# The work ahead of the first attention scores, written out per engine, with four banks for the first value projections

### What is the reference?

```python
B, N, D, NUM_HEADS, DIM_HEAD = 8, 512, 128, 16, 64

def attention(x, ln_gamma, ln_beta, w_qkv, w_out):
    xn = layernorm(x) * ln_gamma + ln_beta
    q, k, v = heads(xn @ w_qkv)                      # 16 heads of 64
    q, k = rope(q), rope(k)                          # all tokens but the first
    attn = softmax(q @ k.T * SCALE)
    return merge_heads(attn @ v) @ w_out

x = x + layernorm(attention(layernorm(x), ...))
x = x + layernorm(ffn(layernorm(x), ...))            # 8 experts, each token takes one
```

### What does the change do?

The loop now starts at pair 0 on every engine but for the bookkeeping, and the rounds -4 to -1 are replaced by a straight list of operations per engine. In it the transpose of the second batch's x comes after the projections of pairs 0 and 1 instead of before all of them. The eight value groups go to four banks in turn (the two halves of st_ps, o_ps, out_ps), not all to scr0. The maxima of pair 0 alternate between mx_ps and st_ps. The swap of pair 0 waits for two of its rope products, not four, and VectorE makes those two first. The roundings of the later weight chunks move behind the first value copies on ScalarE and behind the first rope sum on GpSimd.

```diff
--- before.py
+++ after.py
@@ -78,9 +78,8 @@
 
 def v_groups(n):
 
-    early = {-3: (0, 1), -2: (2, 3, 4), -1: (5, 6, 7)}
     if n < 0:
-        return early.get(n, ())
+        return tuple(range(8)) if n == -1 else ()
     return (n + 8,) if n + 8 < PAIRS else ()
 
 
@@ -247,6 +246,7 @@
         scr0, scr1, o_ps, out_ps = bank
         h_ps = (mx_ps, st_ps)
         z_ps = o_ps[:, 0:D]
+        first_v = (st_ps[:, 0, :], st_ps[:, 1, :], o_ps[:, :], out_ps[:, :])
 
         s_const = sem("s_const")
         s_wqk = [sem(f"s_wqk{i}") for i in range(4)]
@@ -402,7 +402,7 @@
                     sp.dma_start(rden[halves(h), :], rden_row[h:h + 1, :].to_broadcast([DH, N])).then_inc(rden_in, 16)
 
             def swap(j):
-                sp.wait_ge(rope_read, 4 * j + 4)
+                sp.wait_ge(rope_read, 4 * j + 4 if j else 2)
                 ge(sp, rope_added, j)
                 for q in range(4):
                     to, fr = q * HALF, (q ^ 1) * HALF
@@ -452,7 +452,10 @@
                 ge(sp, f_r1, t - NW + 1)
                 sp.dma_start(w1st[:, t % NW, :], w1x[bass.ds(e, 1)].rearrange("o p c -> p (o c)")).then_inc(f_w1[t % NW], 16)
 
-            for n in range(FIRST_PAIR, LAST_PAIR):
+            for j in range(LEAD):
+                swap(j)
+
+            for n in range(LAST_PAIR):
                 b, q = n // NP, n % NP
                 m = n - 2
                 if q == 1 and 0 <= n and b + 2 < B:
@@ -551,14 +554,6 @@
                 g.tensor_tensor(wv_all[:, 1, cols], wv_land[:, cols], wv_all[:, 0, cols].bitcast(F32),
                                 ALU.subtract).then_inc(s_vlo, 1)
 
-            low_weights(0)
-            low_x(0)
-            low_wv(0)
-            low_wv(1)
-            rstd_x(1)
-            for c in range(1, 4):
-                low_weights(c)
-
             def add_rope(j):
                 pool.wait_ge(swap_in, 64 * (j + 1))
                 ge(pool, lo_done, j - 1)
@@ -624,7 +619,21 @@
                                          in_=ores[:, before, :], in_offset=None, bounds_check=B * N - 1,
                                          oob_is_err=False).then_inc(f_out[before], 16)
 
-            for n in range(FIRST_PAIR, LAST_PAIR):
+            low_weights(0)
+            low_x(0)
+            low_wv(0)
+            low_wv(1)
+            rstd_x(1)
+            low_weights(1)
+            pool.wait_ge(rope_read, 4)
+            add_rope(0)
+            low_x(1)
+            low_weights(2)
+            low_weights(3)
+            add_rope(1)
+            add_rope(2)
+
+            for n in range(LAST_PAIR):
                 b, q = n // NP, n % NP
                 if 0 <= n - 1 < PAIRS:
                     add_probs(n - 1, 1)
@@ -690,7 +699,8 @@
                 act.wait_ge(v_proj, G + 1)
                 b, half, t = G // 8, G % 8 // KT, G % KT
                 ge(act, av_done, NP * (b - 1))
-                a.activation(vals[:, b % 2, t, half * N:(half + 1) * N], scr0[:, :], ACT.Copy).then_inc(v_read, 1)
+                ps = first_v[G % 4] if G < 8 else scr0[:, :]
+                a.activation(vals[:, b % 2, t, half * N:(half + 1) * N], ps, ACT.Copy).then_inc(v_read, 1)
 
             def copy_o(n):
                 act.wait_ge(av_done, n + 1)
@@ -786,11 +796,23 @@
             high_x(0)
             high_wv(0)
             high_wv(1)
+            high_weights(1)
+            for G in range(4):
+                copy_v(G)
             norm_x(1)
-            for c in range(1, 4):
-                high_weights(c)
-
-            for n in range(FIRST_PAIR, LAST_PAIR):
+            copy_v(4)
+            copy_v(5)
+            round_qk(0)
+            turn_x(1)
+            copy_v(6)
+            high_x(1)
+            copy_v(7)
+            high_weights(2)
+            high_weights(3)
+            lay_max(0)
+            round_qk(1)
+
+            for n in range(LAST_PAIR):
                 b, q = n // NP, n % NP
                 live = 0 <= n < PAIRS
                 if live:
@@ -886,7 +908,8 @@
                 dve.wait_ge(max_mm, 4 * j + qt + 1)
                 if qt == 0:
                     ge(dve, t_done, j - 1)
-                v.tensor_reduce(mxp[:, j % 2, qt, 0:P:DH], mx_ps[:, :, :], AX.X, ALU.max).then_inc(max_read, 1)
+                ps = st_ps if j == 0 and qt % 2 else mx_ps
+                v.tensor_reduce(mxp[:, j % 2, qt, 0:P:DH], ps[:, :, :], AX.X, ALU.max).then_inc(max_read, 1)
 
             def recip(m):
                 dve.wait_ge(den8_in, 16 * (m + 1))
@@ -1005,7 +1028,23 @@
             dve.wait_ge(s_gconst, 2)
             v.tensor_tensor(tri[:, :, :], over(iota8[:, :], E), under(iota8[:, :], E), ALU.is_ge)
 
-            for n in range(FIRST_PAIR, LAST_PAIR):
+            for i, (t, ps) in enumerate(((1, scr1), (0, scr0))):
+                dve.wait_ge(qk_proj, i + 1)
+                v.tensor_tensor(rope_s[:, t, :], ps[:, :], cs[:, 1, :], ALU.mult).then_inc(rope_read, 1)
+            for t, ps in ((1, scr1), (0, scr0)):
+                v.tensor_tensor(rope_c[:, 0, t, :], ps[:, :], cs[:, 0, :], ALU.mult).then_inc(rope_read, 1)
+            rope_products(1, 1)
+            rope_products(1, 0)
+            for qt in range(KT):
+                maxima(0, qt)
+            low_qk(0)
+            maxima(1, 0)
+            rope_products(2, 1)
+            rope_products(2, 0)
+            maxima(1, 1)
+            maxima(1, 2)
+
+            for n in range(LAST_PAIR):
                 b, q = n // NP, n % NP
                 for kt in range(KT):
                     if max_of(KT * n + kt):
@@ -1091,9 +1130,10 @@
 
             def max_scores(j, qt):
                 pe.wait_ge(hi_done, j + 1)
-                ge(pe, max_read, 4 * j + qt)
+                ge(pe, max_read, 4 * j + qt - (j == 0))
+                ps = st_ps if j == 0 and qt % 2 else mx_ps
                 for h in range(2):
-                    ins = t_.matmul(mx_ps[:, h, :], qk_hi[halves(h), j % 3, 0, qt * P:(qt + 1) * P], qk_hi[halves(h), j % 3, 1, :],
+                    ins = t_.matmul(ps[:, h, :], qk_hi[halves(h), j % 3, 0, qt * P:(qt + 1) * P], qk_hi[halves(h), j % 3, 1, :],
                                     start=True, stop=True)
                 ins.then_inc(max_mm, 1)
 
@@ -1227,7 +1267,51 @@
             pe.wait_ge(s_wo, 16)
             pe.wait_ge(s_cts, 16)
 
-            for n in range(FIRST_PAIR, LAST_PAIR):
+            def first_values(G):
+                pe.wait_ge(s_vlo, G // KT + 1)
+                ge(pe, v_read, G - 3)
+                t, cols = G % KT, slice(G // KT * N, (G // KT + 1) * N)
+                toks = slice(t * P, (t + 1) * P)
+                t_.matmul(first_v[G % 4], xt_hi[:, 0, toks], wv_all[:, 1, cols], start=True, stop=False)
+                t_.matmul(first_v[G % 4], xt_lo[:, 0, toks], wv_all[:, 0, cols], start=False, stop=False)
+                t_.matmul(first_v[G % 4], xt_hi[:, 0, toks], wv_all[:, 0, cols], start=False, stop=True).then_inc(v_proj, 1)
+
+            pe.wait_ge(p_lo, 1)
+            pe.wait_ge(s_wlo, 1)
+            project(scr1, 0, 1)
+            project(scr0, 0, 0)
+            for G in range(4):
+                first_values(G)
+            pe.wait_ge(rope_read, 4)
+            project(scr1, 1, 1)
+            project(scr0, 1, 0)
+            first_values(4)
+            first_values(5)
+            pe.wait_ge(rope_read, 6)
+            turn_x(1)
+            max_scores(0, 0)
+            pe.wait_ge(v_read, 6)
+            max_scores(0, 1)
+            first_values(6)
+            max_scores(0, 2)
+            first_values(7)
+            max_scores(0, 3)
+            pe.wait_ge(max_read, 4)
+            pe.wait_ge(p_xt, 2)
+            for k in range(KT):
+                ins = t_.transpose(scr1[:, k * P:(k + 1) * P], mxp[:, 0, k, :], ident[:, :])
+            ins.then_inc(t_done, 1)
+            max_scores(1, 0)
+            pe.wait_ge(mask_done, 1)
+            pe.wait_ge(rope_read, 8)
+            pe.wait_ge(s_wlo, 2)
+            project(scr1, 2, 1)
+            project(scr0, 2, 0)
+            max_scores(1, 1)
+            max_scores(1, 2)
+            pe.wait_ge(v_read, 8)
+
+            for n in range(LAST_PAIR):
                 for kt in range(KT):
                     s = KT * n + kt
                     if 0 <= n < PAIRS:
```

### What does the profiler show before the change?

One profiled execution on the slowest core, in us unless ns is written; L12 is line 12 of the kernel. 1 busy time (PEld: TensorE's weight loads), 2 busy tenths in 40 slices (PEclk: granted clock), 3 DMA queues, 4 the chain that ended last, 5 costly groups with the idle time before them and its releaser, 6 DMA issues.

```text
span 1130.4 us, 18998 instructions
## 1 busy us (share of the span) xinstructions
PE 1038.0 (92%) x6037; PEld 570.7 (50%) x6037; DVE 719.2 (64%) x1297; ACT 605.3 (54%) x958; POOL 708.8 (63%) x514
## 2 busy tenths in 40 slices
PE   2699999999999999999999999999999997877495
PEld 1355555555545554545455554454455443367495
DVE  2466666676767586667666766676667788135574
ACT  3156555665556645664566457645665444446263
POOL 6246656676577657765777567855675566346364
PEclk9699999999999999999999999999999999989698
DMA  4222223222332223222322232223222321374573
GB/s 130 44 48 58 58 58 77 59 58 58 77 86 58 56 60 96 58 58 54 99 50 58 67 96 58 58 58 85 68 59 57 87 77 39 101 214 128 180 222 94
DMA packets 79823, 90.68 MB, mean 80 GB/s; under 512 B 36442, under 2 KB 54878, under 8 KB 79728
## 3 DMA queue, kind: packets, MB, share of 16 engines
q1 hardware_dynamic: 76432, 81.01, 28.7%
q0 software_dynamic: 3296, 8.46, 2.0%
HBM read 44.83 MB, written 11.49 MB: 50 GB/s over the span
## 4 chain that ended last, share of the span: by engine, by line
PE 72%; POOL 7%; ACT 6%; issue 5%; SPq 4%; DVE 3%; DMA 2%; POOLq 0%; DVEq 0%; ACTq 0%
PE bank L1136 19%; PE st_ps L1119 8%; PE bank L1151 5%; PE bank L1160 5%; PE mx_ps L1096 5%; PE st_ps L1123 4%; PE st_ps L1121 4%; PE st_ps L1125 4%; PE bank L1062 2%; PE bank L1064 2%; PE bank L1063 2%; PE bank L1088 2%; POOL rows L610 2%; ACT probs L721 2%; PE bank L1108 2%
## 5 line engine op out<-in xcount | busy, mean ns | idle before, releaser
L889 DVE TENSOR_REDUCE mxp<-mx_ps 128x2 f32<-128x1024 f32 x256 | 313.0, 1223 | 262.5 <-PE mx_ps L1096 262.2
L570 POOL TENSOR_TENSOR psums<-probs 128x1024 f32<-128x1024 f32 x128 | 308.0, 2406 | 207.2 <-PE bank L1151 178.5
L721 ACT ACTIVATE probs<-st_ps 128x1024 f32<-128x1024 f32 x256 | 261.7, 1022 | 279.1 <-PE st_ps L1125 279.0
L1136 PE MATMUL bank<-probs,vals 128*64 128x512 f32 x1024 | 250.8, 611 | 0.0
L565 POOL TENSOR_TENSOR qk<-rope_c,rope_w 128x1024 f32<-128x1024 f32 x64 | 152.5, 2382 | 27.1 <-DMA rope_w<-rope_s 27.0
L1119 PE MATMUL st_ps<-qk_hi,qk_lo 64*128 64x512 f32 x512 | 128.0, 497 | 9.6 <-ACT probs L721 9.6
L1119 PEld LDWEIGHTS st_ps<-qk_hi,qk_lo 64*128 64x128 f32 x512 | 47.8, 183 | 150.8 <-issue 135.7
L577 POOL TENSOR_TENSOR onorm<-osb,rden 128x512 f32<-128x512 f32 x64 | 82.7, 1292 | 62.1 <-PE bank L1160 62.1
L1136 PEld LDWEIGHTS bank<-probs,vals 128*64 128x64 f32 x1024 | 62.6, 137 | 111.5 <-issue 107.1
L1096 PE MATMUL mx_ps<-qk_hi 64*128 64x512 f32 x512 | 103.2, 399 | 13.9 <-DVE mxp L889 10.1
L876 DVE TENSOR_TENSOR rope_s<-bank,cs 128x512 f32<-128x512 f32 x128 | 87.8, 686 | 41.7 <-PE bank L1064 41.6
(11 more groups left out here) (160 smaller groups left out, 1460.5 us busy)
## 6 DMA issues: line engine op xcount, KB each, us to landing
rope_w<-rope_s SPq DMA_DIRECT2D x256, 128.0 KB, 2.4
rden<-rden_row SPq DMA_DIRECT2D x128, 128.0 KB, 2.9
vals<-in_w1x SPq DMA_DIRECT2D x39, 259.0 KB, 3.0
rows_in<-rows SPq DMA_DIRECT2D x39, 194.0 KB, 2.9
xraw<-in_x SPq DMA_DIRECT2D x8, 256.0 KB, 3.0
xq<-in_x SPq DMA_DIRECT2D x8, 256.0 KB, 3.0
w2s<-in_w2t SPq DMA_DIRECT2D x8, 256.0 KB, 3.3
rows<-fill SPq DMA_DIRECT2D x9, 194.0 KB, 2.4
```

The lines of the kernel that those rows point to most:

```text
L570: g.tensor_tensor(psums[:, half, :, :], probs[:, n % 2, 2 * half, :, :], probs[:, n % 2, 2 * half + 1, :, :], ALU.add).then_inc(pool_sum, 1)
L721: a.activation(probs[:, n % 2, kt, :, :], st_ps[:, :, :], ACT.Exp, scale=SCALE).then_inc(exp_done, 1)
L889: v.tensor_reduce(mxp[:, j % 2, qt, 0:P:DH], mx_ps[:, :, :], AX.X, ALU.max).then_inc(max_read, 1)
L1136: ins = t_.matmul(o_ps[halves(h), :], vals[:, b % 2, kt, c0:c0 + DH], probs[:, n % 2, kt, h, :], start=(kt == 0), stop=(kt == KT - 1))
```

### What were the times without the change?

| | |
|---|---|
| measured, median of 3 | 1134.5 us (1133.16 to 1137.84) |
| profiled execution | 1132.13 us, span 1130.4 us |
| TensorE busy | 1038.0 us, 92% |
| VectorE busy | 719.2 us, 64% |
| GpSimd busy | 708.8 us, 63% |
| ScalarE busy | 605.3 us, 54% |
| one maximum on VectorE (mxp<-mx_ps) | 1223 ns |
| one rope sum on GpSimd (qk<-rope_c,rope_w) | 2382 ns |
| one rope product on VectorE (rope_s, rope_c) | 686 and 680 ns |

### What was expected?

TensorE was taken to bound the kernel from 69.2 us, so what counts is how early that stretch begins. 7 + 8 - 2 = 13 us gained gave 1121 us, with a range of 1116 to 1126.

### Did it help?

New time over old: 0.988, so faster.

The changed kernel takes 1121.03 us, the kernel before in the same comparison 1134.12 us: 13.1 us less, a ratio of 0.988 with a 95% interval of 0.9867 to 0.9892. The profiled execution of the changed kernel has a span of 1118.8 us, against 1130.4 us before.

A forecast was written before the change was run, and what follows sets the result against it.

The forecast's parts named there:

- the pairs themselves would not change: Main loop from 69.2 us: TensorE sets the time, busy 26.10 of 26.10 us, and the change leaves that code alone.
- The lag of 0.3 us in each of the 64 pairs: Pairs start with another lag between engines, each waiting 0.3 us on VectorE: 1141 us; chance of slower 0.02.
- the first projection would start at some 14.2 us, 7 us earlier: Kernel start: with the second batch's transpose moved behind, the first projection no longer starts at 21.20 us; 7 us gained.
- the load of the output weights: Start: next wait ahead of the first projection, issued at 5.75 us with 8.4 us to landing, some 14.2 us.
- the path from the first projection to the first exponential: Before the pairs: products, swap, rope sum, four maxima, negated maxima, pair 1's rope sum; about 31 us, 8 us less.
- some 2 us would be given back in the first live pair: First live pair: pair 2's rope sum comes only 5 us before its maxima are asked for, costing some 2 us.
- The three terms of the prediction, 7, 8 and 2 us: 7 us from the earlier first projection, 8 from the shorter path to the first exponential, 2 given back.

### Why was the prediction right, and where its steps were not?

**The main cause.** The kernel is 13.1 us faster because the pairs, which TensorE fills almost without a gap (820.69 us busy of 826.27), begin 13.6 us earlier (55.53 instead of 69.15 us). Two parts of the change bring most of it. With the second batch's transpose moved behind the first projections alone, the kernel before took 1128.05 us instead of 1134.66, and the pairs began 6.2 us earlier. With the first value projections in four banks alone it took 1128.96 us, and they began 4.8 us earlier. With both it took 1122.49 us, and they began 10.8 us earlier. The other 2.8 us come with the rest of the written-out list, and only with its second bank for the maxima (with one bank the pairs began at 59.98 us, later than the 58.37 us of the kernel before with both parts). With the transpose alone put back in front in the changed kernel, the time was 1128.79 us and the pairs began at 63.49 us.

**That the pairs themselves would not change** was right. From the point where the pairs run on and for 826 us, TensorE is busy for 820.69 us in both kernels, and these stretches are 826.25 and 826.27 us long. The lag of 0.3 us in each of the 64 pairs, named as the way to end slower, did not come.

**That the first projection would start at some 14.2 us, 7 us earlier,** was right in size: 14.05 us, 7.15 us earlier. The wait that ends last there is another than the one named. The prediction named the load of the output weights. The trace names the small affinity table that is issued right behind it, at 6.56 us, and lands 7.3 us later, only some 0.1 us behind the weights.

**That the path from the first projection to the first exponential would fall from 38.9 to about 31 us** was right in its sum: it is 31.46 us (45.51 minus 14.05). The path that it added up was not the one that the kernel takes. It put the four maxima and the negated maxima in front of pair 1's rope sum. In the trace that sum does not wait for them: the four maxima run from 26.22 to 30.84 us and the negated maxima from 31.59 to 32.19, while the sum runs from 33.66 to 36.00 us and waits for GpSimd's roundings. The chain goes over the last value group, its copy and the weight roundings. The prediction did name the roundings in front of that sum, but not that they alone would set its time. With the sum put in front of them, the kernel took 1118.15 us, the pairs began 3.3 us earlier, and the path was 28.0 us long (14.51 to 42.51). So the agreement at 31 us is in part luck: the queue on GpSimd happened to last about as long as the maxima that were put in its place.

**That some 2 us would be given back in the first live pair**, the first one with exponentials, was right in its cause and too much in its size. From the first exponential to the point where the pairs run on it was 9.10 us before (69.15 minus 60.05) and is 10.02 us now, so 0.9 us are given back. Pair 2's rope sum does stand in the chain of waits of the changed kernel there, with its rounding behind it:

```profile
46.31 2.40 POOL qk L560
...
48.73 1.07 ACT qk_hi L719
...
49.84 0.52 PE mx_ps L1136 x2
...
51.62 2.64 DVE qk_lo L904
```

TensorE waits 0.60 us for that rounding. In the kernel before the chain goes over VectorE's rope products instead. Both then go over the same maximum, subtraction (2.6 to 2.7 us) and maximum on VectorE. The three terms of the prediction, 7, 8 and 2 us, measure 7.2, 7.4 and 0.9 us, which makes 13.6 us where it had 13.

**The second bank for the maxima** had no term of its own. With one bank the changed kernel took 1123.04 us, 2.0 us more, and the pairs began 4.5 us later, at 59.98 us. The value groups between the maxima and the roundings behind them come later, and TensorE's granted clock is 0.62 there (25 to 34 us) where it was 1.00 (24.30 to 31.50 us). What follows the start was 1.7 us shorter in that profile, and the intervals of the two times overlap, so its price is known no better than as 2 to 4.5 us.

**What stays open.** The pairs begin 13.6 us earlier, the median time fell by 13.1 and the profiled span by 11.6. The profiled execution of the kernel before took 1132.13 us, 2.0 us under the median of its comparison, and that accounts for the smaller fall of the span. From one profile to another of all eight kernels, what comes after the start differs by up to 2.7 us. The first 826 us of it are alike in all of them, so this arises in the last pairs and the experts' part, and no run was made on it. The rest of the written-out list was not taken apart further than by the second bank for the maxima.

### What carries over to other kernels?

When one engine fills the main loop almost without a gap, a microsecond taken from the work ahead of the loop is about a microsecond of the total (here 13.6 us ahead of it and 13.1 in all), so read the chain there link by link and not by busy shares. Look first for operations that stand early in an engine's order but are needed late (here a transpose for the second batch), and for banks that lie idle while a copy is waited for. After such a change the chain takes another way: read it again, as the next gain lay in a queue of roundings that nobody needed yet.

### What did the runs show of the hardware that was not expected?

A gap in TensorE's work cost something again behind the gap. After 5.63 us of next to no work (31.50 to 37.13 us of the changed kernel) eight matmuls ran at a granted clock of 0.50 with starts mostly 0.43 us apart, where at 1.00 they are 0.23 us apart. The Trainium skill's page "TensorE: Matmul & The Clock Gate", section "Wait — 56ns, not 53.3ns?", has 426.7 ns between starts for 512 columns at the lower level and 215.7 ns at the upper one. The trace agrees with the first and stands at 0.23 us, some 6% more, for the second.

VectorE's subtraction for the low halves took 2.72 us at 51.53 us of the changed kernel, while GpSimd added two probability tiles (50.78 to 53.17 us). Over the kernel before its median is 1.185 us. The Trainium skill's "GPSIMD Engine Reference", section "Specifications", says that GpSimd shares its SBUF interfaces with VectorE and that they contend when a VectorE instruction has two SBUF inputs. The rows fit that: this subtraction has two, and took 1.21 us at 50.63 us of the kernel before, when GpSimd was idle.

The subtraction ended 1.08 us after GpSimd's addition did (54.25 and 53.17 us). In the kernel before it was 1.09 us (67.87 and 66.78), with the additions starting some 0.8 us ahead both times. It looks as if the subtraction ran only when the addition was over. In the queue that held back pair 1's rope sum the two engines look as if they took turns: GpSimd's first weight rounding took 1.27 us and ended at 31.49 us, VectorE's subtraction ended 1.08 us later (32.57), and the second rounding, at 2.24 us, a further 1.12 us later (33.69). So about 1 us of that queue seems to come from VectorE; no run was made that separates it.
